# Attention loop of a gated cross-attention block: the third scores issued ahead of the first key third

## The chip, the cores and the metric

The kernel runs on one core of one Trainium2 chip. The metric is the device time in microseconds, as the median over runs of the whole kernel. A profile is one more execution, with the hardware profiler on.

## What is computed

A block of 32 samples with 56 query rows each attends to a context of 1500 rows per sample, with 8 heads of 16 channels; dense layers and four mixture layers follow. The part that matters here, cut from the reference:

```python
kh = (memory @ wk.T + bk).reshape(Bx, -1, H, d).transpose(0, 2, 1, 3)
vh = (memory @ wv.T + bv).reshape(Bx, -1, H, d).transpose(0, 2, 1, 3)
a = jax.nn.softmax(jnp.einsum('bhnd,bhmd->bhnm', qh, kh) / jnp.sqrt(jnp.float32(d)), axis=-1)
ca = jnp.einsum('bhnm,bhmd->bhnd', a, vh).transpose(0, 2, 1, 3).reshape(Bx, N, Cx)
```

`memory` is the context (32 x 1500 x 128).

## The kernel before

Each engine runs a program written out by hand; semaphores order the engines among each other, and on each engine the order of the code is the order of execution. The attention part is a loop over samples (`sequence(b, par)`, one for each engine). Samples 0, 1, 30 and 31 are written out; 2 to 29 run in a loop of two samples a turn. `par` is the sample's parity, which picks one of two sets of buffers.

In the turn of sample b, TensorE works on three samples at once:

- for b: `scores(b, par, g)` for the three groups g of 500 keys (4 key tiles of 125). Four short matmuls spread the negative maxima into banks 0 to 3 (L1115), and 16 float32 matmuls (32 in the trace) add query times key on top (L1031, tile names q and q_region). ScalarE then takes the exponential of all four banks at once (`probabilities`, L619), and TensorE multiplies the result by the values (`weighted`, L1138). The banks are free for the next scores only when the exponential has read them (`prob_done`).
- for b + 1: the values (`value_tiles`, L1031, kv and t_hi, one third of the keys into bank 7 each time; ScalarE copies a third out with L588 and raises `v_done`), and the running maxima (`maxima(k)`: two matmuls of 500 columns into banks 5 and 6, which VectorE reduces with L779; the pairs are k = 0, 2, ... 10, and a pair waits until the two maxima before it have been read, `max_read`).
- for b + 2: the keys (`key_rows(b + 2, par, r)`, three matmuls of 500 columns for each third r, into banks 7, 7 and 6; ScalarE copies them out with L582 and raises `k_done`).

The bank numbers are one line of the code:

```python
K_BANKS, V_BANKS, SHIFT_BANK = (7, 7, 6), (7, 7, 7), 5
```

So the first key third needs bank 7, which the third value third has just filled: it waits until ScalarE's third value copy of the turn is done (`v_done`). The second key third needs it again, after ScalarE's first key copy (`k_done`). At the end of the turn `swap_sums` and `spread_shift` wait for VectorE's final reduction of the maxima (`neg_max`, L785).

ScalarE's order in a turn is: exponential of group 0, copy of the sums (L626), first value copy, exponential of group 1, second and third value copy, first key copy, exponential of group 2, second and third key copy. POOL turns the copied keys into 16 bits (L443) and splits the next context into high and low halves (L392, L394).

Of the kernel before, what the change touches and what calls it, by code (L numbers as in the profile page):

```python
# [31 lines left out]
def flamingo_block(nc, x, ctx_t, squares, columns, rows, dense, moe_columns, w1, w2, b2, out):  # L32
# [23 lines left out]
    with es:  # L56
# [241 lines left out]
        def is_int(b, v=None):  # L298
            return type(b) is int and (v is None or b == v)
# [729 lines left out]
        def _(pe):  # L1029
            def mm(dst, lhs, rhs, start=True, stop=True):  # L1030
                return nc.tensor.matmul(dst, lhs, rhs, start=start, stop=stop)  # L1031
# [35 lines left out]
            def key_rows(b, par, r):  # L1067

                if r == 0:
                    pe.wait_ge(t_split, b + 1)  # L1070
                dst, keys = bank[K_BANKS[r]][:, 0:KW], slice(r * KW, (r + 1) * KW)
                mm(dst, kv_hi[:, 0, :], t_hi[par][:, keys], True, False)
                mm(dst, kv_hi[:, 0, :], t_lo[par][:, keys], False, False)
                mm(dst, kv_lo[:, 0, :], t_hi[par][:, keys], False, True).then_inc(k_mm, 1)

            def value_tiles(b, par, g, i0=0, i1=GT):

                for i in range(i0, i1):
                    t = GT * g + i
                    dst, keys = bank[V_BANKS[g]][0:KP, i * P:(i + 1) * P], slice(t * KP, (t + 1) * KP)  # L1080
                    mm(dst, t_hi[par][:, keys], kv_hi[:, 1, :], True, False)
                    mm(dst, t_hi[par][:, keys], kv_lo[:, 1, :], False, False)
                    last = mm(dst, t_lo[par][:, keys], kv_hi[:, 1, :], False, True)
                if i1 == GT:
                    last.then_inc(v_mm, 1)

            def maximum(b, par, k):

                r, st = divmod(k, STRIPS)
                rows = slice(st * SR, (st + 1) * SR)  # L1090
                if k == 0:
                    pe.wait_ge(q16_done, b + 1)
                if st == 0:
                    pe.wait_ge(k16_done, b * GROUPS + (r + 1))
                mm(bank[M_BANKS[k]][0:PAIR, 0:KW], q16[par][rows, :], k16[par][rows, r * KW:(r + 1) * KW]).then_inc(max_mm, 1)

            def spread_shift(b):

                pe.wait_ge(neg_ready, b + 1)
                for st in range(STRIPS):  # L1100
                    last = mm(bank[SHIFT_BANK][st * SR:(st + 1) * SR, 0:PAIR], neg_max[0:PAIR, st:st + 1].to_broadcast([PAIR, SR]),
                              ident[0:PAIR, 0:PAIR])
                last.then_inc(shift_mm, 1)

            def scores(b, par, g):

                if g == 0:
                    pe.wait_ge(q32_done, b + 1)
                    pe.wait_ge(shift_ready, b + 1)
                if not (is_int(b, 0) and g == 0):  # L1110

                    pe.wait_ge(prob_done, b * GROUPS + g)
                for st in range(STRIPS):
                    rows = slice(st * SR, (st + 1) * SR)
                    nc.tensor.matmul(bank[st][0:KP, 0:QW].rearrange("p (t n) -> p t n", t=GT), scale_h[rows, 0:KP],  # L1115
                                     shift16[par][rows, None, :].to_broadcast([SR, GT, PAIR]), start=True, stop=False)
                for i in range(GT):
                    t = GT * g + i
                    for st in range(STRIPS):
                        rows = slice(st * SR, (st + 1) * SR)  # L1120
                        last = mm(bank[st][0:KP, i * PAIR:(i + 1) * PAIR], k32[par][rows, t * KP:(t + 1) * KP],
                                  q32[par][rows, :], False, i == GT - 1)
                last.then_inc(score_mm, 1)

            def weighted(b, par, g, ring, i0=0, i1=GT):

                if i0 == 0:
                    pe.wait_ge(prob_done, b * GROUPS + (g + 1))
                    if g == 0:
                        pe.wait_ge(v_done, b * GROUPS + GROUPS)  # L1130
                        if not is_int(b, 0):

                            pe.wait_ge(o_copied, b)
                for i in range(i0, i1):
                    t = GT * g + i
                    for half in range(2):
                        for st in range(STRIPS):
                            last = nc.tensor.matmul(bank[4][st * SR:(st + 1) * SR, half * NQ:(half + 1) * NQ], v_own[par][0:KP, t, 2 * st + half, :],  # L1138
                                                    probs[ring][0:KP, st, i * PAIR + half * NQ:i * PAIR + (half + 1) * NQ],
                                                    start=t == 0 and half == 0, stop=t == KT - 1, skip_group_check=True)  # L1140
                if i1 == GT:
                    last.then_inc(pv_mm, 1)

            def swap_sums(b):

                pe.wait_ge(o_copied, b + 1)
                mm(bank[SHIFT_BANK][:, P:P + PAIR], swap[:, :], o_raw[:, :]).then_inc(own_mm, 1)
# [76 lines left out]
            def sequence(b, par):  # L1224
                more, keys = not is_int(b, B - 1), not (is_int(b) and b >= B - 2)

                def maxima(k):

                    if k == 0:
                        if not (is_int(b) and b < 2):  # L1230
                            pe.wait_ge(inv_ready, b - 1)
                        pe.wait_ge(k_done, b * GROUPS + 2 * GROUPS)
                    else:
                        pe.wait_ge(max_read, (b + 1) * MAXES + k)
                    maximum(b + 1, 1 - par, k)
                    maximum(b + 1, 1 - par, k + 1)

                scores(b, par, 0)
                if more:
                    maxima(0)  # L1240
                if not is_int(b, 0):
                    weighted(b - 1, 1 - par, 2, 1 - par)
                if more:
                    value_tiles(b + 1, 1 - par, 0, 0, 2)
                    maxima(2)
                    value_tiles(b + 1, 1 - par, 0, 2, 4)

                scores(b, par, 1)
                if more:
                    maxima(4)  # L1250
                    pe.wait_ge(v_done, b * GROUPS + (GROUPS + 1))
                    value_tiles(b + 1, 1 - par, 1)
                weighted(b, par, 0, par, 0, 2)
                if more:
                    maxima(6)
                weighted(b, par, 0, par, 2, 4)
                if more:
                    pe.wait_ge(v_done, b * GROUPS + (GROUPS + 2))
                    value_tiles(b + 1, 1 - par, 2)
                    maxima(8)  # L1260
                if keys:
                    pe.wait_ge(v_done, b * GROUPS + 2 * GROUPS)
                    key_rows(b + 2, par, 0)

                scores(b, par, 2)
                if more:
                    maxima(10)
                weighted(b, par, 1, 1 - par)
                if keys:
                    pe.wait_ge(k_done, b * GROUPS + (2 * GROUPS + 1))  # L1270
                    key_rows(b + 2, par, 1)
                if not is_int(b, 0):
                    if more:
                        pe.wait_ge(neg_ready, b + 2)
                    else:
                        pe.wait_ge(inv_ready, B - 2)
                    swap_sums(b - 1)
                if more:
                    spread_shift(b + 1)
                if keys:  # L1280
                    key_rows(b + 2, par, 2)

            seq_pairs(pe, sequence)
            weighted(B - 1, 1, 2, 1)
            pe.wait_ge(inv_ready, B - 1)
# [209 lines left out]
```

## Time and profile before

| what | value |
|---|---|
| median of 3 runs | 963.0 us (962.79 to 963.07) |
| the profiled execution | 960.99 us, span 959.2 us |
| PE busy in the span | 883.7 us (92%) |
| DVE, ACT, POOL busy | 632.5, 588.9, 587.0 us (66, 61, 61%) |
| TensorE clock, mean granted | 0.975 of full speed |

The span runs from the first to the last instruction. PE is TensorE's matmuls, PEld its weight loads, DVE is VectorE, ACT ScalarE. The profiled execution took 2.0 us less than the median of the timed runs.

### The profile page before, as it was taken

The page shows a single profiled execution, that of the slowest core. Times are in us where ns is not written, and L with a number is a line of the kernel's source. Part 1 is how long each engine was busy: PE and PEld are TensorE (multiplying, and loading weights), DVE is VectorE, ACT ScalarE, POOL GpSimd, SP SyncE. Part 2 cuts the span into 40 slices and gives each one's busy share as a digit, 9 for nine tenths or more (in the row PEclk, how much of TensorE's full clock was granted, in tenths as well). Part 3 has the DMA queues.
Part 4 walks back from the last instruction along what each step waited for, and adds up shares of the span by engine and source line. Part 5 has one row for each costly group of instructions (what it writes and reads, how often), then busy time and mean ns, then how long its engine had stood idle before and what let it go on. Part 6 is the DMA issues. An engine that isn't in the chain of part 4 may idle for free.

```text
span 959.2 us, 38133 instructions
## 1 busy us (share of the span) xinstructions
PE 883.7 (92%) x16376; PEld 639.1 (67%) x16376; DVE 632.5 (66%) x1324; ACT 588.9 (61%) x783; POOL 587.0 (61%) x843
## 2 busy tenths in 40 slices
PE   3679999999999999999997776999999999999997
PEld 2337666766766766776775342777777877787776
DVE  6445666666666666666664464788878787887765
ACT  4415655665556565566563454877767776777774
POOL 7543655655655655665566156898878887987120
PEclk9959999999999999999999888999999999999999
DMA  8001111011111111111102000000101010000000
GB/s 281 33 33 35 36 65 64 32 64 64 35 61 64 40 57 64 52 44 64 32 1 90 0 1 1 2 8 40 45 1 45 1 45 2 2 0 1 12 10 20
DMA packets 10272, 37.10 MB, mean 39 GB/s; under 512 B 1112, under 2 KB 4824, under 8 KB 9184
## 3 DMA queue, kind: packets, MB, share of 16 engines
q1 hardware_dynamic: 9776, 35.39, 10.9%
q8 instruction: 46, 0.75, 0.3%
q10 hardware_dynamic: 432, 0.81, 0.3%
q14 instruction: 18, 0.15, 0.1%
HBM read 35.28 MB, written 0.92 MB: 38 GB/s over the span
## 4 chain that ended last, share of the span: by engine, by line
PE 82%; DVE 6%; ACT 6%; POOL 2%; issue 2%; DMA 1%; SPq 0%; ACTq 0%; DVEq 0%; POOLq 0%
PE psum L1031 68%; PE psum L1138 9%; PE psum L1115 3%; ACT q_region L588 2%; ACT q_region L693 1%; DVE q_region L954 1%; ACT q_region L698 1%; DVE stats L737 1%; ACT z_tm L569 1%; DMA x_tm<-in_x 1%; DVE part_max L779 1%; POOL ln_scale L383 1%; PE psum L1308 1%; DVE y_tm L974 1%; PE psum L1053 0%
## 5 line engine op out<-in xcount | busy, mean ns | idle before, releaser
L779 DVE TENSOR_REDUCE part_max<-psum 112x1 f32<-112x500 f32 x384 | 242.6, 673 | 132.0 <-PE psum L1031 132.0
L443 POOL TENSOR_TENSOR q_region<-q_region,ones 128x500 f16<-128x500 f32 x96 | 97.8, 1019 | 198.1 <-ACT q_region L582 198.0
L619 ACT ACTIVATE q_region<-psum 125x1792 f32<-125x1792 f32 x96 | 159.8, 1665 | 88.6 <-PE psum L1031 88.6
L954 DVE TENSOR_TENSOR q_region<-q_region 128x1792 f16<-128x1792 f32 x64 | 136.2, 2128 | 82.0 <-ACT q_region L698 81.8
L693 ACT ACTIVATE q_region<-psum,b_fold 128x448 f32<-128x448 f32 x256 | 145.4, 632 | 70.2 <-PE psum L1031 68.8
L1031 PE MATMUL psum<-q_region 128*112 128x128 f16 (+2 forms) x1920 | 168.5, 246 | 0.0
L1031 PEld LDWEIGHTS psum<-q_region 128*112 128x112 f16 (+1 forms) x1920 | 128.3, 124 | 31.4 <-issue 0.8
L698 ACT CAST q_region<-q_region 128x1792 f16<-128x1792 f32 x64 | 107.9, 1686 | 2.0
L1138 PE MATMUL psum<-q_region 125*32 125x56 f32 x6144 | 102.4, 215 | 1.7 <-issue 1.7
L1138 PEld LDWEIGHTS psum<-q_region 125*32 125x32 f32 x6144 | 83.3, 110 | 27.5 <-issue 25.0
L1031 PEld LDWEIGHTS psum<-q,q_region 32*125 32x125 f32 x3072 | 101.5, 187 | 0.1
L1031 PE MATMUL psum<-q,q_region 32*125 32x112 f32 x3072 | 100.6, 269 | 0.0
L394 POOL TENSOR_TENSOR t_lo<-t,t_hi 128x1500 f16<-128x1500 f32 x32 | 97.2, 3038 | 2.7
L582 ACT ACTIVATE q_region<-psum 128x500 f32<-128x500 f32 x96 | 56.4, 587 | 65.8 <-PE psum L1031 65.7
L1031 PE MATMUL psum<-w_hi,q_region 128*112 128x128 f16 x1024 | 96.3, 219 | 0.0
L1031 PEld LDWEIGHTS psum<-w_hi,q_region 128*112 128x112 f16 x1024 | 93.5, 130 | 0.9
L588 ACT ACTIVATE q_region<-psum 125x512 f32<-125x512 f32 x96 | 57.2, 595 | 58.6 <-PE psum L1031 58.6
L1031 PE MATMUL psum<-w_lo,q_region 128*112 128x128 f16 x512 | 92.4, 219 | 0.0
L1031 PE MATMUL psum<-q_region,q 32*112 32x500 f16 x384 | 80.9, 402 | 4.6 <-DVE part_max L779 2.9
L1031 PE MATMUL psum<-kv_hi,t_hi 128*125 128x128 f16 x384 | 79.5, 239 | 1.4 <-ACT q_region L588 1.4
L1031 PE MATMUL psum<-kv_lo,t_hi 128*125 128x128 f16 x384 | 73.3, 223 | 0.0
L1031 PE MATMUL psum<-kv_hi,t_lo 128*125 128x128 f16 x384 | 73.1, 223 | 0.0
(173 smaller groups left out, 1658.6 us busy)
## 6 DMA issues: line engine op xcount, KB each, us to landing
t<-in_ctx_t SPq DMA_DIRECT2D x32, 750.0 KB, 4.2
w_raw<-in_w SPq DMA_DIRECT2D x8, 1024.0 KB, 4.7
x_tm<-in_x SPq DMA_DIRECT2D x4, 224.0 KB, 6.9
out<-x_tm SPq DMA_DIRECT2D x4, 224.0 KB, 2.5
squares_s<-in_squares ACTq DMA_DIRECT2D x1, 576.0 KB, 5.0
dense_s<-in_dense SPq DMA_DIRECT2D x1, 512.0 KB, 11.3
rows_s<-in_rows ACTq DMA_DIRECT2D x1, 201.0 KB, 6.9
b_raw<-in_b SPq DMA_DIRECT2D x8, 2.0 KB
```

The source lines that it names most:

```text
L394: T(t_lo[par][:, :], t32[par][:, :], t_hi[par][:, :], sub).then_inc(t_split, 1)
L443: T(k16[par][:, keys], k32[par][:, keys], ones32[:, 0:1].to_broadcast([P, KW]), mul).then_inc(k16_done, 1)
L582: nc.scalar.activation(k32[par][:, r * KW:(r + 1) * KW], bank[K_BANKS[r]][:, 0:KW], ACT.Copy, scale=1.0 / WS).then_inc(k_done, 1)
L588: nc.scalar.activation(v_own[par][0:KP, GT * g:GT * (g + 1), :, 0:HD], bank[V_BANKS[g]][0:KP, :].rearrange("p (t h w) -> p t h w", t=GT, h ...
L619: nc.scalar.activation(probs[ring][0:KP, :, :], psum[0:KP, 0:STRIPS, 0:QW], ACT.Exp).then_inc(prob_done, 1)
L693: nc.scalar.activation(h32[par][:, q, :], bank[q][:, 0:CW], ACT.Gelu, scale=1.0 / WS, bias=b1_fold[l % 2][:, k:k + 1]).then_inc(gelu_done, 1)
L698: nc.scalar.copy(h_hi[par], h32[par]).then_inc(hhi_done, 1)
L779: V.tensor_reduce(out=part_max[0:PAIR, st, r:r + 1], in_=bank[M_BANKS[k]][0:PAIR, 0:KW], axis=AX.X, op=ALU.max).then_inc(max_read, 1)
L954: V.tensor_tensor(h_lo[par], h32[par], h_hi[par], sub).then_inc(hlo_done, 1)
L1031: return nc.tensor.matmul(dst, lhs, rhs, start=start, stop=stop)
L1115: nc.tensor.matmul(bank[st][0:KP, 0:QW].rearrange("p (t n) -> p t n", t=GT), scale_h[rows, 0:KP], shift16[par][rows, None, :].to_broadcast ...
L1138: last = nc.tensor.matmul(bank[4][st * SR:(st + 1) * SR, half * NQ:(half + 1) * NQ], v_own[par][0:KP, t, 2 * st + half, :], probs[ring][0: ...
```

## The change

Within the turn of each sample, TensorE issues `scores(b, par, 2)` straight behind the fifth pair of maxima, and the first key third (with its wait for the third value copy) behind those scores. The sixth pair of maxima stood behind the scores, and now stands behind the key third. No instruction is added or removed, and no other engine's program changes.

```diff
                     pe.wait_ge(v_done, b * GROUPS + (GROUPS + 2))
                     value_tiles(b + 1, 1 - par, 2)
                     maxima(8)
+
+                scores(b, par, 2)
                 if keys:
                     pe.wait_ge(v_done, b * GROUPS + 2 * GROUPS)
                     key_rows(b + 2, par, 0)
-
-                scores(b, par, 2)
                 if more:
                     maxima(10)
                 weighted(b, par, 1, 1 - par)
```

On TensorE, in the looped turn of an odd sample, from the fifth pair of maxima to the sixth (L1115 and the f32 matmuls on q_1 are the third scores, the three matmuls on t_hi, t_lo and kv are the first key third):

```order
 L1031 MATMUL psum<-q_region,q_0 112x500
+L1115 MATMUL psum<-shift_1,scale_h 125x448 [waits prob_done]
+L1115 MATMUL psum<-shift_1,scale_h 125x448 x3
+L1031 MATMUL psum<-q_1,q_region 125x112 x16
 L1070 REGISTER_ALU [waits v_done]
 L1031 MATMUL psum<-t_hi,kv_hi 128x500 [waits t_split]
 L1031 MATMUL psum<-t_lo,kv_hi 128x500
 L1031 MATMUL psum<-t_hi,kv_lo 128x500
-L1115 MATMUL psum<-shift_1,scale_h 125x448 [waits prob_done]
-L1115 MATMUL psum<-shift_1,scale_h 125x448 x3
-L1031 MATMUL psum<-q_1,q_region 125x112 x16
```

The scores now stand between the fifth pair and the register instruction that carries the wait for `v_done`. The even sample's turn differs in the same way, and takes the scores' register instruction (L1112) along.

On ScalarE, whose program is the same before and after, the stretch that answers to it (two value copies, first key copy, exponential of group 2, second key copy):

```order
L588 ACTIVATE q_region<-psum 125x32x16 [waits v_mm] x2
L581 ISA
L582 ACTIVATE q_region<-psum 128x500 [waits k_mm]
L619 ACTIVATE q_region<-psum 125x1792 [waits pv_mm,score_mm]
L581 REGISTER_ALU
L582 ACTIVATE q_region<-psum 128x500 [waits k_mm]
```

Nothing moves here: the first key copy still stands ahead of the third exponential, whose scores TensorE now makes first.

## Rows read from the trace of the kernel before

**Rows 1.** The page's busy times: us, share of the span, instructions.
```profile
PE 883.7 (92%) x16376; PEld 639.1 (67%) x16376; DVE 632.5 (66%) x1324; ACT 588.9 (61%) x783; POOL 587.0 (61%) x843
```

**Rows 2.** Waits of PE in the attention loop (86 to 540 us): total, times, longest.
```profile
PE psum L1031 <- ACT q_region L588: 8.3, 29, 0.3
```

**Rows 3.** One sample's turn by engine: busy us (instructions), granted clock, DMA share.
```profile
406.43:420.70 14.27, 13.92 (x368) 9.87 (x369) 9.06 (x16) 8.58 (x11) 8.18 (x8) 1.00 0.15 53
```

**Rows 4.** Timeline of PE there: start, us, instruction, count, idle before.
```profile
400.92 0.42 PE L1031 MATMUL psum<-q_region,q 32*112 32x500 f16 x2
401.27 0.27 PE L1031 MATMUL psum<-kv_hi,t_hi 128*125 128x128 f16 x1
...
406.15 0.22 PE L1031 MATMUL psum<-kv_hi,t_lo 128*125 128x128 f16 x1
406.43 0.41 PE L1031 MATMUL psum<-q_region,q 32*112 32x500 f16 x2
407.13 0.38 PE L1031 MATMUL psum<-t_hi,kv_hi 128*128 128x500 f16 x1 [0.29 <-ACT q_region L588]
...
407.56 0.37 PE L1031 MATMUL psum<-t_hi,kv_lo 128*128 128x500 f16 x1
407.86 0.41 PE L1115 MATMUL psum<-shift,scale_h 32*125 32x448 f16 x4
...
408.97 0.37 PE L1031 MATMUL psum<-q_region,q 32*112 32x500 f16 x2
409.27 0.99 PE L1138 MATMUL psum<-q_region 125*32 125x56 f32 x64
410.20 0.39 PE L1031 MATMUL psum<-t_hi,kv_hi 128*128 128x500 f16 x1
...
410.63 0.38 PE L1031 MATMUL psum<-t_hi,kv_lo 128*128 128x500 f16 x1
410.89 0.47 PE L1031 MATMUL psum<-o_raw,swap 128*128 128x112 f32 x2
...
412.36 0.41 PE L1115 MATMUL psum<-shift,scale_h 32*125 32x448 f16 x4
```

**Rows 5.** Timeline of ACT in the same turn.
```profile
403.10 1.67 ACT L619 ACTIVATE q_region<-psum 125x1792 f32<-125x1792 f32 x1 [0.64 <-PE psum L1031]
...
406.40 0.60 ACT L588 ACTIVATE q_region<-psum 125x512 f32<-125x512 f32 x1 [1.15 <-PE psum L1031]
407.97 0.59 ACT L582 ACTIVATE q_region<-psum 128x500 f32<-128x500 f32 x1 [0.97 <-PE psum L1031]
409.21 1.66 ACT L619 ACTIVATE q_region<-psum 125x1792 f32<-125x1792 f32 x1 [0.65 <-PE psum L1031]
```

**Rows 6.** Timeline of DVE in the same turn.
```profile
405.03 1.26 DVE L779 TENSOR_REDUCE part_max<-psum 112x1 f32<-112x500 f32 x2 [0.51 <-PE psum L1031]
406.87 1.26 DVE L779 TENSOR_REDUCE part_max<-psum 112x1 f32<-112x500 f32 x2 [0.58 <-PE psum L1031]
409.38 1.26 DVE L779 TENSOR_REDUCE part_max<-psum 112x1 f32<-112x500 f32 x2 [1.24 <-PE psum L1031]
410.67 0.17 DVE L785 TENSOR_REDUCE neg_max<-part_max 112x4 f32<-112x12 f32 x1
```

**Rows 7.** Timeline of sample 30's turn, which projects no keys.
```profile
506.25 0.42 PE L1031 MATMUL psum<-q_region,q 32*112 32x500 f16 x2
...
507.80 1.66 ACT L619 ACTIVATE q_region<-psum 125x1792 f32<-125x1792 f32 x1 [0.90 <-PE psum L1031]
...
508.01 0.42 PE L1031 MATMUL psum<-q_region,q 32*112 32x500 f16 x2 [0.30 <-DVE part_max L779]
```

**Rows 8.** Stretches right behind the attention loop; columns as in rows 3.
```profile
530.00:535.00 5.00, 3.90 (x9) 2.21 (x10) 0.68 (x1) 1.77 (x5) 0.00 (x0) 0.50 0.00 0
```

**Rows 9.** Timeline of PE there.
```profile
531.10 1.01 PE L1046 MATMUL psum<-ident,z_tm 112*128 112x112 f32 x4 [4.03 <-ACT z_tm L569]
```

## The prediction

> **What bounds the kernel now.** I read the busy times first: TensorE's matmuls fill 92% of the span, and no other engine passes 66% [rows 1]. An average says little about one stage, so I cut out one turn of the attention loop, from one fifth pair of maxima to the next: it lasts 14.27 us, of which TensorE is busy 13.92, at the full granted clock, while ACT is busy 8.58 and VectorE 9.06 [rows 3]. TensorE is the bound there, and only its own idle time can be won.
>
> Then I asked what TensorE waits for in this loop. One wait repeats: a matmul waits for L588, the copy of the values out of bank 7, 29 times, 8.3 us in all, 0.29 us each [rows 2]. The window begins behind sample 0, whose turn has the same wait, so it is 30 times: once in each turn that projects keys. The timeline shows the place. The last value matmul of the third starts at 406.15 and the fifth pair at 406.43; ScalarE's copy runs from 406.40 to 407.00; the first key matmul starts at 407.13 [rows 4, 5]. The reader is to see that TensorE has only one pair of maxima (0.35 us) to do while a copy of 0.60 us frees the bank that it needs next.
>
> **The change, step by step.** I count from S, the start of the fifth pair (406.43).
>
> Before: keys at S+0.70, third scores at S+1.43, sixth pair at S+2.54, weighted sums at S+2.84, second key third at S+3.77, swap at S+4.46, next sample's first scores at S+5.93 [rows 4].
>
> *The stall goes.* Behind the fifth pair now come the scores. They need banks 0 to 3, free since the second exponential ended at 403.10 + 1.67 = 404.77, 1.7 us before S [rows 5]. So they start without a wait. How soon behind the pair? A pair that is followed by other work with no wait took 0.35 us until the next start (400.92 to 401.27) [rows 4]. The same neighbours as in the new order, fifth pair and then third scores, stand once in the trace already, in sample 30, which has no keys: there the exponential starts 507.80 - 506.25 = 1.55 us after the pair [rows 7], while it usually starts 409.21 - 407.86 = 1.35 us after its scores [rows 4, 5]. By that the scores begin only 0.20 us behind the pair. Sample 30 has no register instructions between them, a looped turn has one in the even sample. I take the middle, S+0.27.
>
> The scores occupy TensorE 1.11 us until the next start (407.86 to 408.97), and I add 0.05 because a pair behind scores is a little cheaper than elsewhere (0.30 against 0.35). So the first key third starts at about S+1.43. Its bank is free at 407.00 = S+0.57, plus the 0.13 us that the start took after the copy: S+0.70. That leaves 0.73 us of slack, and the wait is gone. The cover is the scores themselves; without it the wait is back at 0.29 us or more.
>
> Three key matmuls take 0.43 to the start of the third, then 0.30 to the next work (407.56 to 407.86): the sixth pair starts at S+2.16 where scores cost nothing extra, at S+2.09 with the full overlap of sample 30, and at S+2.24 with none. Before it was S+2.54. The gain at the sixth pair is thus 0.30 to 0.45, in the middle 0.38.
>
> *What stands behind it.* The sixth pair waits until VectorE has read the fifth. In sample 30 that wait bound, and the pair started at S+1.76 [rows 7]; here it starts 0.33 us or more later, so it is free. From the sixth pair to the swap two paths run: TensorE's own (weighted sums, second key third: 1.92 us, 408.97 to 410.89) and VectorE's (0.41 until its reductions start, 1.26, the final reduction at 410.67, the swap 0.22 after that) [rows 4, 6]. They end together before, and both begin with the sixth pair, so both move ahead by the same amount. At most 0.03 to 0.05 is lost: behind a pair that does not follow scores the next work starts 0.05 later.
>
> *ScalarE.* The first key copy started 0.41 after the third key matmul started (407.56 to 407.97) and takes 0.59. Now that matmul starts at S+1.86, so the copy runs S+2.27 to S+2.86. The second key third needs it and comes at S+2.16 + 0.35 + 0.93 = S+3.44: slack about 0.45. Behind the copy stands the third exponential, which starts near S+2.8. That is the moment at which it starts today (409.21 = S+2.78), though its scores are ready 1.2 us sooner. It ends near S+4.5 (1.66), and the next sample's scores need its banks at S+5.93 - 0.36 = S+5.57. The slack falls from 1.5 to 1.1 us, and nothing waits.
>
> POOL and the DMA queues issue nothing new, and the keys of b + 2 that POOL converts are first used in the next turn.
>
> *Sum.* 0.36 us a turn, 30 turns: 10.8 us. The ends are 30 x 0.29 = 8.7 (only the idle time shown) and 30 x 0.45 = 13.5 (full overlap). The profiled execution took 960.99, so a profile of after should read about 950.2; the median was 2.0 higher, 963.0, and 963.0 - 10.8 = 952.2.
>
> *One more unknown.* Behind the loop the granted clock falls to its lower level, 1.2 GHz, for a while: 0.50 in 530 to 535, where TensorE had waited 4.03 us for the first dense stage [rows 8, 9]. Everything there moves 11 us ahead, and such a stretch may come out longer or shorter. Five microseconds at half clock with 3.9 us of work are worth about 2 us; I widen by 2 us on either side.
>
> **The rivals.**
>
> *B, the exponential binds: no change, 963.0.* Since the exponential keeps its place behind the key copy, relative to S it does not move at all. If the next scores hung on it, the turn would not get shorter. The Trainium skill ("TensorE: Matmul & The Clock Gate", section "Architectural detail: the array is 16× 32×32, not 1× 128×128") says that ScalarE and VectorE work strictly in order, so ScalarE cannot take the ready scores first; by that rule alone the change would leave the time at 963.0. For B: scores ready at S+1.6, exponential only at S+2.8. Against it: it ends 409.21 + 1.66 = 410.87 today, 1.49 us before the scores that need its banks (412.36), and a turn would have to shorten by all of that before it binds [rows 4, 5].
>
> *C, half comes back at the swap: 957.6.* The swap started right when `neg_max` was ready, so VectorE's chain has no slack [rows 4, 6]. If VectorE's reductions of the fifth pair are slower beside the scores, or the sixth pair's start lags, some 0.18 of the 0.36 us turns into a wait for `neg_max`: 963.0 - 30 x 0.18 = 957.6. Against it: the reductions take 1.26 us beside every kind of TensorE work in this turn.
>
> *D, slower: the second key third waits for bank 7.* It waits for the first key copy, which moves from 1.64 us ahead of it (408.56 to 410.20) to about 0.58. Each microsecond by which the copy is later than S+2.86 costs nothing up to 0.45 us, then eats the gain, and beyond about 0.8 the kernel is slower. That happens if the copy falls behind the exponential: exponential from S+1.6 to S+3.3, copy to S+3.9, second key third at S+4.0 instead of S+3.77, 0.23 us a turn, 963.0 + 6.9 = 969.9. Against it: ScalarE's program has the copy first, as the rows of the order show.
>
> **How the numbers follow.** The forecast that the stall goes and nothing takes its place gets 0.81, C 0.08, B 0.07, D 0.04. The likeliest time is 952.2. Its own bounds are 963.0 - 13.5 = 949.5 and 963.0 - 8.7 = 954.3; with 2 us for the clock at the lower end and about 1 at the upper, where C begins, the range is 947.5 to 955.5. It leaves out B, D, C and the tails. About 0.2%, 1.9 us, is what a measurement of this kernel can tell from no change. Faster by more than that: the forecast and C, 0.89; same: B, 0.07; slower: D, 0.04.
>
> **What would show it.** In the profile of after, TensorE's wait for L588 is gone from the loop's waits; a turn lasts about 13.9 us instead of 14.27; from the fifth to the sixth pair it is about 2.16 us instead of 2.54; the third exponential starts about 2.8 us behind the fifth pair and follows the key copy without a wait for TensorE. I am wrong if TensorE waits for L619 (B), for L785 or L779 (C), or for L582 (D), each some 0.2 us or more in a turn, or if the loop gets shorter as said and the stages behind 530 us longer.

## The result and the profile after

The changed kernel takes 952.11 us (950.53 to 953.6, 4 runs), the kernel before 962.89 us beside it: 0.9888 of the time, 95% interval 0.987 to 0.9905. Forecast were 952.2 us, and 947.5 to 955.5. In a second set of 5 runs it took 950.91 us against 963.04, 0.988 (0.986 to 0.990).

First the waits. TensorE's waits in the looped turns (86 to 490 us), as in [rows 2], now have no line at all for its matmuls: the wait for L588 has gone and no other has come. One turn by engine, from one fifth pair to the next, with the columns of [rows 3]:

```profile
400.26:414.17 13.91, 13.85 (x367) 10.01 (x368) 9.06 (x16) 8.37 (x11) 8.19 (x8) 1.00 0.14 53
```

A turn lasts 13.91 us instead of 14.27, and TensorE is busy all but 0.06 of it. VectorE and POOL are busy as long as before; TensorE's 13.85 us (13.92) and ScalarE's 8.37 (8.58) are a little less, on ScalarE because the records of instructions that follow each other without a gap overlap by 0.11 us. What is missing is the gap. The other turns agree: from one swap to the next (the swap is `swap_sums` at the end of a turn), 27 intervals in the loop last 14.27 to 14.28 us before and 13.90 to 13.91 after.

TensorE's timeline in that turn, matmuls and the weight load of one pair, answers to [rows 4]:

```profile
400.26 0.42 PE L1031 MATMUL psum<-q_region,q 32*112 32x500 f16 x2
400.28 0.58 PE L1115 MATMUL psum<-shift,scale_h 32*125 32x448 f16 x3
...
400.52 0.35 PE L1115 MATMUL psum<-shift,scale_h 32*125 32x448 f16 x1
...
401.66 0.38 PE L1031 MATMUL psum<-t_hi,kv_hi 128*128 128x500 f16 x1
...
402.40 0.12 PEld L1031 LDWEIGHTS psum<-q_region,q 32*112 32x112 f16 x2 [0.41 <-DVE part_max L779]
402.40 0.42 PE L1031 MATMUL psum<-q_region,q 32*112 32x500 f16 x2
402.75 0.99 PE L1138 MATMUL psum<-q_region 125*32 125x56 f32 x64
403.67 0.39 PE L1031 MATMUL psum<-t_hi,kv_hi 128*128 128x500 f16 x1
...
404.11 0.37 PE L1031 MATMUL psum<-t_hi,kv_lo 128*128 128x500 f16 x1
404.37 0.47 PE L1031 MATMUL psum<-o_raw,swap 128*128 128x112 f32 x2
404.77 0.40 PE L1031 MATMUL psum<-ident,neg_max 112*32 112x112 f32 x8
...
405.84 0.41 PE L1115 MATMUL psum<-shift,scale_h 32*125 32x448 f16 x4
```

Behind the fifth pair (S = 400.26) the first key third starts at 1.40 us, the sixth pair at 2.14 (before: 2.54), the second key third at 3.41 (3.77), the swap at 4.11 (4.46), the next scores at 5.58 (5.93). The rows on `neg_max` at 404.77 are the spread of the maxima (`spread_shift`). ScalarE's timeline, which answers to [rows 5]:

```profile
400.24 0.60 ACT L588 ACTIVATE q_region<-psum 125x512 f32<-125x512 f32 x1 [1.15 <-PE psum L1031]
402.51 0.59 ACT L582 ACTIVATE q_region<-psum 128x500 f32<-128x500 f32 x1 [1.67 <-PE psum L1031]
402.99 1.66 ACT L619 ACTIVATE q_region<-psum 125x1792 f32<-125x1792 f32 x1
```

The value copy runs as before, now beside the scores. The third exponential has no idle time ahead of it: it stands behind the key copy, 2.73 us behind the fifth pair (2.78 before), and ends at 404.65, 1.19 us before the scores that need its banks. VectorE's timeline, which answers to [rows 6]:

```profile
400.71 1.26 DVE L779 TENSOR_REDUCE part_max<-psum 112x1 f32<-112x500 f32 x2 [0.58 <-PE psum L1031]
402.85 1.26 DVE L779 TENSOR_REDUCE part_max<-psum 112x1 f32<-112x500 f32 x2 [0.88 <-PE psum L1031]
404.15 0.17 DVE L785 TENSOR_REDUCE neg_max<-part_max 112x4 f32<-112x12 f32 x1
```

The fifth pair had been read at 401.97, 0.43 us before the sixth started. The weight load of the sixth pair names VectorE as what ended its idle time, but by then that had long been done: it starts with its matmul, in its turn.

### The profile page after: what moved, and what is told of

It reads as the page before. It is cut to its first block, busy times and chain, and to the rows that moved or that the text cites. A ratio compares the mean times of both kernels' runs of the same rounds, so it can differ in the third digit from the quotient of the medians.

```text
span 951.8 us, 38133 instructions
## 1 busy us (share of the span) xinstructions
PE 884.3 (93%) x16376; PEld 645.0 (68%) x16376; DVE 633.0 (67%) x1324; ACT 582.7 (61%) x783; POOL 588.5 (62%) x843
## 4 chain that ended last, share of the span: by engine, by line
PE 85%; DVE 6%; ACT 4%; POOL 2%; issue 2%; DMA 1%; SPq 0%; ACTq 0%; DVEq 0%; POOLq 0%
PE psum L1031 71%; PE psum L1138 10%; PE psum L1115 3%; ACT q_region L693 1%; DVE q_region L954 1%; ACT q_region L698 1%; DVE stats L737 1%; ACT z_tm L569 1%; DMA x_tm<-in_x 1%; DVE part_max L779 1%; POOL ln_scale L383 1%; PE psum L1308 1%; PE psum L1053 0%; DVE y_tm L974 0%; POOL z_grp L491 0%
## 5 line engine op out<-in xcount | busy, mean ns | idle before, releaser
L1031 PEld LDWEIGHTS psum<-q,q_region 32*125 32x125 f32 x3072 | 105.5, 187 | 0.1
L1031 PE MATMUL psum<-q,q_region 32*125 32x112 f32 x3072 | 104.7, 270 | 0.0
L588 ACT ACTIVATE q_region<-psum 125x512 f32<-125x512 f32 x96 | 57.2, 596 | 58.5 <-PE psum L1031 58.5
```

Source lines behind the costliest of these rows:

```text
L588: nc.scalar.activation(v_own[par][0:KP, GT * g:GT * (g + 1), :, 0:HD], bank[V_BANKS[g]][0:KP, :].rearrange("p (t h w) -> p t h w", t=GT, h ...
```

## The experiments

All times are medians; the ratio is to the kernel before on the same chip. "Turn" is the time from one fifth pair to the next in the profile.

**ScalarE takes the exponential first.** Is the exponential's late place behind the key copy (rivals B and D) worth anything? TensorE's order is as changed.

```diff
-                if keys:
-                    key_copy(b + 2, par, 0, 1)
                 probabilities(b, 2, par)
                 if keys:
-                    key_copy(b + 2, par, 1, GROUPS)
+                    key_copy(b + 2, par, 0, GROUPS)
```

> TensorE's order as changed; ScalarE takes the third exponential ahead of the first key copy. My theory (the exponential has 1.1 us of slack, the copy under 0.6): the copy ends about 3.7 us behind the fifth pair instead of 2.84, the second key third starts at about 3.85 instead of 3.41, each turn is some 0.4 us longer than with the change, and the kernel takes 965 us (963 to 967), as rival D priced it. If it was the exponential that bound the turn (rival B), it gets faster than 952.

It took 957.4 us (0.9948, 0.993 to 0.9965): slower than the change by 5.3 us, where I had expected 13. (The 965 us was not D's own price, 969.9: it put the second key third at 3.85 us, D at 4.0.) TensorE's and ScalarE's timeline of one turn:

```profile
402.54 0.42 PE L1029 MATMUL psum<-q_region,q 32*112 32x500 f16 x2
...
404.08 1.67 ACT L619 ACTIVATE q_region<-psum 125x1792 f32<-125x1792 f32 x1 [0.97 <-PE psum L1029]
...
405.64 0.58 ACT L582 ACTIVATE q_region<-psum 128x500 f32<-128x500 f32 x1
406.28 0.39 PE L1029 MATMUL psum<-t_hi,kv_hi 128*128 128x500 f16 x1 [0.27 <-ACT q_region L582]
...
406.71 0.37 PE L1029 MATMUL psum<-t_hi,kv_lo 128*128 128x500 f16 x1
406.92 0.37 PE L1029 MATMUL psum<-o_raw,swap 128*128 128x112 f32 x2
...
407.22 0.40 PE L1029 MATMUL psum<-ident,neg_max 112*32 112x112 f32 x8
...
416.63 0.42 PE L1029 MATMUL psum<-q_region,q 32*112 32x500 f16 x2
```

The wait for the copy is there, and the second key third comes 3.74 us behind the pair instead of 3.41. But the turn is only 0.18 us longer (416.63 - 402.54 = 14.09). The reader is to compare the steps from the last key matmul to the swap and from the swap to the spread of the maxima: here 0.21 us (406.71 to 406.92) and 0.30 (to 407.22), with the change 0.26 (404.11 to 404.37) and 0.40 (to 404.77). Something at the swap costs 0.15 us in the changed kernel and does not here. Set beside the kernel before, this accounts for the turn: the second key third starts 0.03 us sooner than there (3.74 against 3.77), and 0.15 us is saved behind it, so 14.27 - 0.03 - 0.15 = 14.09.

**The wait covered by other work.** Does it matter what covers the third value copy?

```diff
                     maxima(8)
+                weighted(b, par, 1, 1 - par, 0, 2)
                 if keys:
                     pe.wait_ge(v_done, b * GROUPS + 2 * GROUPS)
                     key_rows(b + 2, par, 0)
 
                 scores(b, par, 2)
                 if more:
                     maxima(10)
-                weighted(b, par, 1, 1 - par)
+                weighted(b, par, 1, 1 - par, 2, 4)
```

> The order of before, but the first half of the second weighted sums stands between the fifth pair and the first key third, so the wait for the third value copy has a cover other than the scores. If the wait itself is the cost, whatever covers it, the turn loses 0.35 us and the kernel takes 952 to 953 us. My theory says that what counts is when the sixth pair starts, since VectorE's chain from there to the swap has no slack: the pair moves from 2.54 to about 2.66 us behind the fifth, the swap from 4.46 to 4.58, and the kernel takes 963 to 967 us although the wait is gone.

It took 969.23 us, slower than before (1.0073, 1.0056 to 1.009), and slower by 2 us than the upper end of what I had expected. TensorE's timeline:

```profile
412.28 0.42 PE L1031 MATMUL psum<-q_region,q 32*112 32x500 f16 x2
...
413.16 0.38 PE L1031 MATMUL psum<-t_hi,kv_hi 128*128 128x500 f16 x1
...
415.01 0.37 PE L1031 MATMUL psum<-q_region,q 32*112 32x500 f16 x2
...
416.93 0.47 PE L1031 MATMUL psum<-o_raw,swap 128*128 128x112 f32 x2 [0.28 <-DVE neg_max L785]
```

The keys wait for nothing, the sixth pair starts at 2.73 instead of 2.54, and the time lost shows up as a wait for `neg_max`; from swap to swap a turn lasts 14.45 us. So removing the wait gains nothing by itself. Here the sixth pair came later, and the half of the weighted sums that stood between it and the swap was gone, so TensorE had to wait for VectorE's reductions. What each of the two costs alone this run does not tell.

**The sixth pair straight behind the scores.** If its start counts, is it best as early as possible?

```diff
                 scores(b, par, 2)
+                if more:
+                    maxima(10)
                 if keys:
                     pe.wait_ge(v_done, b * GROUPS + 2 * GROUPS)
                     key_rows(b + 2, par, 0)
-                if more:
-                    maxima(10)
```

> The change, but the sixth pair of maxima stands straight behind the third scores and the first key third behind the pair. My theory: the pair waits for VectorE's reading of the fifth pair and starts at 1.76 us instead of 2.14, TensorE idles some 0.35 us there, TensorE's own work then binds at the swap (4.44 instead of 4.11), and the kernel takes 960 to 963 us. If the start of the sixth pair alone set the turn, it would be 0.35 us shorter than with the change: about 941 us.

It took 957.34 us (0.9946, 0.9928 to 0.9964): worse than the change, though better than I expected. TensorE's timeline:

```profile
404.69 0.42 PE L1031 MATMUL psum<-q_region,q 32*112 32x500 f16 x2
...
406.45 0.42 PE L1031 MATMUL psum<-q_region,q 32*112 32x500 f16 x2 [0.30 <-DVE part_max L779]
...
409.11 0.37 PE L1031 MATMUL psum<-o_raw,swap 128*128 128x112 f32 x2
409.41 0.40 PE L1031 MATMUL psum<-ident,neg_max 112*32 112x112 f32 x8
...
418.80 0.42 PE L1031 MATMUL psum<-q_region,q 32*112 32x500 f16 x2
```

The pair waits for VectorE and starts at 1.76 as expected, the swap at 4.42 (expected 4.44). But the turn is 14.11, not 14.27: again the swap and the spread follow quickly, with `neg_max` ready long before. So the earliest sixth pair is not the best either: with the first key third behind it, TensorE's own work up to the swap is the longer of the two paths.

**The order of the strips.** The scores' matmuls use 32 rows of the array each, in four strips; the fifth pair stands on strips 0 and 1. Do the scores overlap the fifth pair because they lie on other strips of the array?

```diff
-                for st in range(STRIPS):
+                order = (2, 3, 0, 1) if g == 2 else range(STRIPS)
+                for st in order:
```

(in both loops of `scores`)

> The change, with the four strips of the third scores issued in the order 2, 3, 0, 1 (the fifth pair works on strips 0 and 1). If the scores overlap the pair because they lie on other strips of the array, the two free strips can start with the pair: up to 0.13 us less a turn, 948 to 951 us. If the overlap does not depend on the strips, 952 us as with the change.

It took 952.84 us (0.9908, 0.9891 to 0.9925), and the first key third starts 1.40 us behind the fifth pair as with the change (414.36 against 412.96; in the next turn 1.39). The order of the strips makes no difference to the time. That does not speak against the strips. TensorE's timeline of the odd sample's turn:

```profile
426.87 0.42 PE L1031 MATMUL psum<-q_region,q 32*112 32x500 f16 x2
426.87 0.40 PE L1116 MATMUL psum<-shift,scale_h 32*125 32x448 f16 x2
...
427.12 0.35 PE L1116 MATMUL psum<-shift,scale_h 32*125 32x448 f16 x1
...
427.12 0.35 PE L1116 MATMUL psum<-shift,scale_h 32*125 32x448 f16 x1
```

Two of the four first matmuls of the scores start with the pair, and the other two 0.25 us later. With the change it is the same, in the order 0 to 3: two at 400.28, two at 400.52, behind a pair at 400.26. There the trace has the weight load that carries the scores' wait (the first of the four in the code, on strip 0) at 400.31, behind two other loads at 400.28; with strips 2 and 3 first, the load with the wait starts at 426.87, with the pair. That fits the strips: the matmuls on the two free ones start at once in either order, ahead of those that stand before them in the code if need be, so the new order had nothing left to gain. Which strip a record belongs to is not in the trace, so this is argued from the load with the wait, not read off. It does show that on TensorE the order of the code is not in every case the order of execution.

**The swap's hidden wait.** With the exponential first, and with the pair straight behind the scores, swap and spread were quicker. The swap's matmul row shows no idle time, but its weight load has a row of its own. The timeline of the weight loads in the kernel before:

```profile
410.89 0.30 PEld L1031 LDWEIGHTS psum<-o_raw,swap 128*128 128x128 f32 x2 [0.37 <-DVE neg_max L785]
```

and in the kernel after:

```profile
404.37 0.30 PEld L1031 LDWEIGHTS psum<-o_raw,swap 128*128 128x128 f32 x2 [0.37 <-DVE neg_max L785]
```

Both wait, 30 times between 86 and 540 us, 11.6 us in all. Here the wait is real: `neg_max` is ready at 404.32 (410.84 before), 0.05 us before the load starts. The swap itself does not use `neg_max`; it shares bank 5 with the maxima, and needs only that the pair's first maximum has been read. The edit:

```diff
                     if more:
-                        pe.wait_ge(neg_ready, b + 2)
+                        pe.wait_ge(max_read, (b + 1) * MAXES + (MAXES - 1))
```

On the changed kernel:

> The change, and the swap waits only until bank 5's maximum of the sixth pair has been read, not for the final reduction neg_max; the spread of the maxima behind it still waits for that. My theory: with the change the swap's weight load waits 0.37 us for neg_max (it shows on the weight loads alone), and swap and spread take 0.15 us longer than where neg_max is ready early, in both kernels alike. Without that wait a turn takes 13.76 us instead of 13.91, and the kernel 947.5 us (946 to 949.5). If the wait costs nothing because the matmul row shows no idle time there, 952 us as with the change.

It took 945.86 us (0.9823, 0.9799 to 0.9846), just below what I had expected. TensorE's matmuls and weight loads, and VectorE's final reduction:

```profile
410.56 0.42 PE L1031 MATMUL psum<-q_region,q 32*112 32x500 f16 x2
...
414.40 0.37 PE L1031 MATMUL psum<-t_hi,kv_lo 128*128 128x500 f16 x1
414.40 0.40 PEld L1031 LDWEIGHTS psum<-o_raw,swap 128*128 128x128 f32 x2
414.44 0.17 DVE L785 TENSOR_REDUCE neg_max<-part_max 112x4 f32<-112x12 f32 x1
414.61 0.37 PE L1031 MATMUL psum<-o_raw,swap 128*128 128x112 f32 x2
...
424.31 0.42 PE L1031 MATMUL psum<-q_region,q 32*112 32x500 f16 x2
```

The load now runs beside the last key matmul, before `neg_max` exists, and a turn takes 13.75 us instead of 13.91. On the kernel before:

> The kernel before, with the same edit to the swap's wait alone. If the hidden wait at the swap cost the same before and after the change, it gains the same 0.15 us a turn here: 958.5 us (957 to 960). If it appeared only with the change, 963 us.

It took 958.53 us (0.9961, 0.9945 to 0.9978), as expected; from swap to swap a turn lasts 14.11 us instead of 14.27. On the kernel with the exponential first:

> The change with the third exponential ahead of the first key copy, and the swap's wait relaxed. There neg_max is ready well before the swap already, so the edit should do nothing: 957.5 us (956 to 959). If the edit gains by itself, whatever neg_max does, 953 us.

It took 957.11 us (0.9945, 0.9923 to 0.9967), the same as without the edit, and so is the turn, 14.08 to 14.09 us. So the edit gains only where the swap waits for `neg_max`. In the turn it gains the same 0.15 to 0.16 us before the change and after it; the medians gain 4.0 us before and 6.3 after, and spread too much to tell more.

**A quarter of the weighted sums ahead of the fifth pair.** The fifth pair still waits for VectorE a little: it starts 0.28 us behind the last value matmul (399.98 to 400.26), where the second pair of a turn, behind value matmuls too, needs 0.16 (400.76 to 400.92 before). Can that be filled?

```diff
                     value_tiles(b + 1, 1 - par, 2)
+                weighted(b, par, 1, 1 - par, 0, 1)
+                if more:
                     maxima(8)
...
-                weighted(b, par, 1, 1 - par)
+                weighted(b, par, 1, 1 - par, 1, 4)
```

(on top of the relaxed wait)

> The change with the swap's wait relaxed, and the first quarter of the second weighted sums (0.25 us) moved ahead of the fifth pair, which waits about 0.13 us for VectorE there. With neg_max no longer binding, the sixth pair may come 0.1 us later at no cost, so the wait at the fifth pair is filled with work that leaves the end of the turn: 0.1 us a turn below the kernel with the relaxed wait, 944.5 us (942.5 to 947). If VectorE's chain of maxima still binds, 947.5 us or more.

It took 950.28 us (0.9873, 0.9844 to 0.9902), a miss. A turn takes 13.76 us (409.24 to 423.00), no less than without the moved quarter. The quarter occupies 0.33 us until the pair starts (408.91 to 409.24), more than the 0.25 that I had taken from a quarter of the whole.

**The three once more**, 5 runs each on one chip.

> The changed kernel once more, unaltered, for a closer number beside the next two on one chip. My theory that the gain is 0.36 us in each of 30 turns: 952 us, and 10.5 to 11 us less than before between the same two points around the loop; what differs from run to run lies ahead of the loop and behind it, where the granted clock steps. If part of the gain came from elsewhere, the stretch around the loop would gain less than the whole.

> The change with the relaxed wait at the swap, once more: 947.5 us by 0.15 us a turn below the change alone; 945.9 if the earlier median holds.

> The same with a quarter of the second weighted sums ahead of the fifth pair, once more. In its loop a turn was as long as without the moved quarter, so theory says the same time as the kernel above, 946 to 948 us; if the moved quarter costs something outside the loop in every run, 950 us as measured before.

They took 950.91 (0.988), 946.99 (0.9848, 0.982 to 0.9876) and 951.23 us (0.9879, 0.9858 to 0.9901). The kernel with the relaxed wait is faster than the change alone by 6 us between the first measurements of each (on two chips), whose intervals lie apart, and by 4 us in this set, where the intervals overlap (0.982 to 0.9876 and 0.986 to 0.990). That the gain is real is shown by the turns: 13.74 to 13.76 us in both its profiles, 13.90 to 13.91 in both of the change alone.

For the changed kernel I had also expected 10.5 to 11 us between two points around the loop. They are 65.77 and 511.09 us in its second profile, a matmul of the prologue and the last swap but one, which makes 10.12 us less than before: a miss by a little, although its turns are as long as in the first profile.

The moved quarter costs about 4 us again. These don't come from the turns, nor from anything up to the last swap but one, which both its profiles reach at 506.25 and 506.37 us, against 507.70 and 506.41 with the relaxed wait alone. They come behind it, where the granted clock steps between its two levels. The rows of this set, first with the relaxed wait alone, then with the moved quarter:

```profile
506.00:635.00 129.00, 104.92 (x859) 66.32 (x859) 80.17 (x259) 74.31 (x129) 76.17 (x156) 0.92 0.05 16
506.00:635.00 129.00, 103.74 (x843) 66.15 (x832) 77.05 (x251) 71.78 (x124) 73.31 (x152) 0.89 0.03 9
```

The first profiles of the two kernels have the same 0.92 and 0.89. By an estimate from these rows that is 129 x 0.03 = 3.9 us of full clock, about what is lost. How the moved quarter brings the lower clock about stays open.

## Why the prediction was right

*The stall.* Forecast was 0.36 us in each of 30 turns; measured are 14.27 - 13.91 = 0.36, or 10.8 us, and the medians differ by 10.78 and 12.13. That the first median came within 0.1 us of the forecast is luck, as the second set shows. The cover is what I said, the scores: the keys start 0.82 us after the value copy's end (401.66 against 400.84). The overlap of pair and scores that sample 30 showed holds in the looped turns too: the keys start at 1.40, forecast 1.43 (middle), in the even sample's turn (415.57 against 414.17) as in the odd one's. My reading that the scores begin only 0.20 us behind the pair was off, though. The start of the exponential gives what the overlap is worth, not the start of the scores: two of their matmuls start 0.02 us behind the pair and two 0.26.

*What stands behind it.* The sixth pair came at 2.14 (forecast 2.16) and did not wait for VectorE, as it did at 1.76 with the pair straight behind the scores. The 0.05 us that I had deducted behind it are there: 0.40 gained at the pair, 0.35 at the swap. The sum was a little lucky here. By my own terms it was 0.38 less 0.03 to 0.05, so 0.33 to 0.35, and I wrote 0.36 without saying why; the pair gained 0.02 more than I had reckoned. That the wait as such does not decide is shown by the cover with weighted sums, which removes it and is slower than before; and the start of the pair alone does not either, since with the pair at 1.76 the turn was longer than with the change. What decides is the later of the two paths from the pair to the swap, as I had described them.

*ScalarE.* The first key copy ran from 2.25 to 2.84 (forecast 2.27 to 2.86) and the exponential from 2.73. Rival B is excluded by the change itself: the exponential stayed where it was behind the fifth pair, and the turn got shorter by 0.36 us. (Bringing the exponential 1.2 us forward made the kernel slower, but that run also delays the key copy, so alone it would not show this.) The rule of the Trainium skill behind it ("TensorE: Matmul & The Clock Gate", section "Architectural detail: the array is 16× 32×32, not 1× 128×128"), that ScalarE works strictly in order, agrees with the trace: the exponential followed the copy without idle time, its scores long ready; what I drew from that rule alone, no change in the time, did not come. The late exponential cost nothing, because the next scores need its banks only 1.19 us later. Rival D's mechanism is real, its price was not: I had 0.23 us a turn more than before, 969.9 us, and the run gave 957.4, faster than before. The copy came 0.2 us sooner than I reckoned (3.10 against 3.3), which left the second key third at 3.74 us instead of 4.0, and the sum lacked the next point.

*What the working missed.* I wrote that the swap started right when `neg_max` was ready, and that TensorE's path and VectorE's end together there, so I counted nothing for a wait; the swap's matmul row shows no idle time. The wait cost 0.15 us a turn, in both kernels. It cancels between before and after, so the forecast did not suffer; it did make me overprice D, the exponential first, and the pair straight behind the scores.

*The profiled execution.* I said a profile of after should read 950.2, and it read 953.6. The loop gained what was forecast, but TensorE reached it later and lost a little behind it: a matmul of the prologue, which the change does not touch, starts at 65.33 before and at 67.59 after, and the last swap but one at 520.77 and 512.33. That is 8.44 us gained there, of which 10.70 lie between the two points and -2.26 ahead of them, and another 1.05 us were lost behind them. The second profile of the same kernel read 950.76, with the same prologue matmul at 65.77. I had looked for such differences behind the loop only, and they come ahead of it as well. My text widened the range by 2 us on either side for the clock and the range itself by 2 below and 1 above; neither was needed for the medians.

## What to carry to other kernels

Where the engine that bounds a loop waits for a buffer that another engine is just emptying, look for work further down its queue whose inputs are long ready, and put it ahead of the wait; then follow each later engine's chain to the next point where two paths meet, since the gain is only what arrives there. Covering the same wait with work that delays that chain made this kernel slower. Read the weight loads' rows beside the matmuls': a wait that has no idle time in the matmul row can still cost, and a wait that asks for more than its instruction needs is cheap to relax. But check when the releaser was done: the swap's load started 0.05 us behind it and the wait was real, the sixth pair's 0.43 us behind it and it was not.

## What the runs showed of the hardware

- A weight load that waited 0.37 us for a semaphore cost 0.15 us a turn although the matmul behind it shows no idle time. Without the wait the load starts beside the last matmul ahead of it (414.40 for both), and the swap's matmuls take 0.37 instead of 0.47 us.
- Behind a pair of 32-row matmuls (500 columns) on two strips, two of four other 32-row matmuls started within 0.02 us of it and two about 0.25 us behind it (400.28 and 400.52 behind 400.26; 426.87 and 427.12 behind 426.87), in either order of the strips, and the next work came 1.39 to 1.40 us behind the pair. A 128-row matmul behind such a pair, before, started 0.35 us after it (400.92 to 401.27).
- The changed kernel varied by 3.1 and 2.4 us within its two sets, the one with the relaxed wait by up to 6.5, and two profiles of the changed kernel differ by 1.8 us ahead of the loop, where the granted clock is at its lower level, 1.2 GHz, for a while (0.50 in 60 to 75 us).
